# Sixteen row buffers and a deeper expert pipeline, paid for with nine prefetched batches

## The chip, the cores and the metric

The kernel runs on one core of a Trainium2 chip. The metric is the device time of one execution in microseconds (us), lower is better. Engines by their names in the profile: PE (matrix products and transposes; PEld is its weight loads, PEldq its sequencer), DVE and ACT (elementwise work), POOL (here mostly indirect DMAs), SP (issues DMAs).

## The reference

All arrays are float32. There are 32 batches of 256 tokens with 256 features. The first half is a two-way cross-attention, the second half a mixture of 16 experts with the best 4 for each token:

```
x = x + xattn(layernorm(x), ctx)          # 8 heads of 64, both directions, then Wout and bout
h = layernorm(x).reshape(-1, 256)         # 8192 tokens
probs = softmax(h @ gate_w.T); w, idx = top_k(probs, 4); w = w / sum(w)
g, u = h @ w1[e], h @ w3[e]               # for each chosen expert e, 256 -> 128
y_e = (silu(g) * u) @ w2[e]               # 128 -> 256
out = x + sum over the 4 chosen experts of w_e * y_e
```

## The kernel before, in words

The program has three stages. Every engine has its own instruction stream, and semaphores tie them together; there is no planner, and the order on each engine is written out by hand.

**Attention.** A loop over the batches. For each token it also routes: the normalised row is written four times into a DRAM table `x_rows`, one copy in the region of each chosen expert, with the index of its place in `y_rows` in an extra column D. The row after the attention (the "middle row") goes to `mid_rows`.

**Experts.** The rows are worked through in groups of 256 that all belong to one expert. There are always 144 groups (`GROUPS`). A table in SBUF, `table_row`, gives each group's first row and its expert. For group j:

- SP `load_group` (L447 to L450) reads the first row from the table and loads the group's 256 rows into `xg[j % LOADS]`. `next_group` (L454) does so for the later groups: it first waits until PE has transposed the group that held the buffer (`xg_t`) and until that group's results have been written out (`y_sent`), since POOL's write takes its row indices from column D of the same buffer.
- PE transposes the rows into `p_xt` (L1368, 4 transposes).
- ACT copies them to `xgT_hi` (L749), DVE subtracts to get the rounding rest `xgT_lo` (L1059). A product of two split operands takes three passes (`PASSES`): hi by hi, hi by lo, lo by hi.
- PE reads the expert's number from the table (`expert_of`, L1355, a load into a register of its sequencer) and multiplies by the gate and up weights into `p_gu` (L1379, 12 matmuls). `expert_of` stands between the transposes and these matmuls.
- ACT takes the tanh (L734), DVE makes silu(g) * u with two instructions (L1044, L1047), PE transposes it into `p_at` (L1389, 2 transposes), ACT and DVE split that (L739, L1053).
- PE multiplies by the down weights into `p_y` (L1397, 6 matmuls), ACT copies the result to one of four `y_out` buffers (L744), POOL writes it to `y_rows` with two indirect DMAs of 128 rows (`return_group`, L573).

PE's 24 instructions that use the array belong, in step j of its stream, to four groups: transposes of j+1, gate and up of j, second transposes of j-1, down of j-2. Each of PE's buffers in PSUM, and `xgT`, `gated`, `actT` in SBUF, exists twice. `stage_b` (L356) writes the steps of the first 8 groups (and those ahead of them) in line, then a hardware loop (`Fori`, L360) whose body holds 8 steps, then the last 8 groups and the steps behind them in line. The loop has 16 passes.

**Output.** When all of `y_rows` is written, SP loads for each batch the four expert rows of every token (`y_in`, 4 buffers, L481), DVE adds them with their weights onto the middle rows `z[b]` (L1073, 8 instructions a batch), and ACT issues the store of the batch (L756). The middle rows of the first 24 batches (`Z_AHEAD`) are loaded during the expert stage, one after each of SP's loads for groups 8 to 31 (L470); those of the last 8 are loaded beside their `y_in` (L483).

Space: the prefetched middle rows `z_ahead` lie where the raw late weights (`late_slots`) lay before; `late_lo` counts the pieces of those that DVE has used up.

Of the kernel before, what the change touches and what calls it, by code (L numbers as in the profile page):

```python
# [6 lines left out]
F32 = mybir.dt.float32  # L7
# [38 lines left out]
def xattn_moe_kernel(nc, x, ctx, Wq1, Wk1, Wv1, Wq2, Wk2, Wv2, alpha_attn, Wout, bout,  # L46
# [25 lines left out]
    LOADS = 8  # L72
    Z_AHEAD = 24
# [11 lines left out]
    with ExitStack() as stack:  # L85
# [76 lines left out]
        with ExitStack() as later:  # L162
            with ExitStack() as loading:
                late_slots = [sb(f"late_slot{i}", [P, PIECE], stack=loading)[:, :] for i in range(E // 2 + E // 4)]

            z_ahead = [sb(f"z_ahead{i}", [P, ST, D], stack=later) for i in range(Z_AHEAD)]
            wgu_lo = sb("wgu_lo", [P, E, KT, 2, I], F32R, later)
# [3 lines left out]
            xg = [sb(f"xg{i}", [P, 2, ROW], stack=later) for i in range(LOADS)]  # L171
# [12 lines left out]
            ends = plan("ends", [P, E])  # L184
            past = plan("past", [P, TC, E])
            pastn = plan("pastn", [P, TC, E])
            texp = plan("texp", [P, TC])
            tstart = plan("tstart", [P, TC])
            trow = plan("trow", [P, TC])
            table = plan("table", [P, 2, TC])  # L190
            base_i = plan("base_i", [P, E], I32)
        with ExitStack() as last:
            sb("z_held", [P, Z_AHEAD * ST * D], stack=last)
# [196 lines left out]
        def _(sp):  # L390
# [75 lines left out]
            sp.wait_ge(late_lo, LATE)  # L466
# [114 lines left out]
        def _(act):  # L581
# [147 lines left out]
            def group(j, r):  # L729
                if exists(j - 1):  # L730
                    i = (r + 1) % 2
                    act.wait_ge(gu_done, j)
                    wait(act, act_t, j - 2)
                    act.activation(gated[i][:, :, :], p_gu[:, i, :, 0:I], ACT.Tanh, scale=0.5).then_inc(tanh_done, 1)  # L734
                if exists(j - 2):
                    i = r % 2
                    act.wait_ge(act_t, j - 1)
                    wait(act, down_done, j - 3)
                    act.copy(flat(actT[i][0][:, :, :]), p_at[:, i, 0:2 * P]).then_inc(actT_hi, 1)  # L739
                if exists(j - 3):  # L740
                    i, o = (r + 1) % 2, (r + 1) % 4
                    act.wait_ge(down_done, j - 2)
                    wait(act, y_sent[o], 8 * (j - 3 - o))
                    act.copy(flat(y_out[o][:, :, :]), flat(p_y[:, i, :, :])).then_inc(y_set, 1)  # L744
                if exists(j + 1):
                    i = (r + 1) % 2
                    act.wait_ge(xg_t, j + 2)
                    wait(act, gu_done, j)
                    act.copy(flat(xgT[i][0][:, :, :, :]), flat(p_xt[:, i, :, :, :])).then_inc(xgT_hi, 1)  # L749

            stage_b(act, group, before=1, after=3)


# [7 lines left out]
        def _(dve):  # L761
# [277 lines left out]
            def group(j, r):  # L1039
                if exists(j - 1):  # L1040
                    i = (r + 1) % 2
# [7 lines left out]
                if exists(j - 2):  # L1049
                    i = r % 2  # L1050
                    dve.wait_ge(actT_hi, j - 1)
                    wait(dve, down_done, j - 3)
                    dve.tensor_tensor(flat(actT[i][1][:, :, :]), p_at[:, i, 0:2 * P],  # L1053
                                      flat(actT[i][0][:, :, :]).bitcast(F32), ALU.subtract).then_inc(actT_lo, 1)
                if exists(j + 1):
                    i = (r + 1) % 2
                    dve.wait_ge(xgT_hi, j + 2)
                    wait(dve, gu_done, j)
                    dve.tensor_tensor(flat(xgT[i][1][:, :, :, :]), flat(p_xt[:, i, :, :, :]),  # L1059
                                      flat(xgT[i][0][:, :, :, :]).bitcast(F32), ALU.subtract).then_inc(xgT_lo, 1)  # L1060
            stage_b(dve, group, before=1, after=2)
# [17 lines left out]
        def _(pe):  # L1079
# [279 lines left out]
            def group(j, r):  # L1359
                if exists(j - 2) and r < 2:  # L1360
                    experts[(r - 2) % LOADS] = expert_of(j - 2)
                if exists(j + 1):
                    i = (r + 1) % 2
                    pe.wait_ge(xg_in[(r + 1) % LOADS], xg_loads(j + 1, r + 1))
                    wait(pe, xgT_lo, j)
                    for n in range(2):
                        for k in range(KT):
                            mm = pe.transpose(p_xt[:, i, n, k, :], xg[(r + 1) % LOADS][:, n, k * P:(k + 1) * P], ident[:, :])  # L1368
                    mm.then_inc(xg_t, 1)
                if exists(j):  # L1370
                    i = r % 2
# [12 lines left out]
                if exists(j - 1):  # L1384
                    i = (r + 1) % 2
                    pe.wait_ge(act_set, j)
                    wait(pe, actT_lo, j - 2)
# [3 lines left out]
                if exists(j - 2):  # L1391
                    i = r % 2
                    pe.wait_ge(actT_lo, j - 1)
                    wait(pe, y_set, j - 3)
                    for n in range(2):
                        for m, (h, a) in enumerate(PASSES):
                            mm = pe.matmul(p_y[:, i, n, :], actT[i][h][:, n, :],  # L1397
                                           wdn[a][:, bass.ds(experts[(r - 2) % LOADS], 1), :].rearrange("p e d -> p (e d)"),
# [7 lines left out]
            stage_b(pe, group, before=1, after=2)  # L1406
# [25 lines left out]
```

## Time and profile before

| | |
|---|---|
| median of 3 runs | 2078.9 us (2078.42 to 2081.09) |
| the profiled execution, its own time | 2082.6 us |
| its span (first to last instruction) | 2080.8 us |
| PE busy in the span | 1866.5 us (90%) |
| mean granted clock of PE | 0.955 |

The profile is of one execution. Times in it count from the start of the span. The attention runs to about 1531 us, the experts from there to about 1965 us, the output from there to the end. The granted clock is a share of PE's full speed.

### The profile page before, as it was taken

To read this page: it belongs to the slowest core of one execution; us is meant where nothing else is said; L and a number is where in the kernel's file an instruction comes from. 1 tells how busy PE (TensorE), PEld (TensorE's weight loads), DVE (VectorE), ACT (ScalarE), POOL (GpSimd) and SP (SyncE) were. 2 spreads that over 40 slices of the span, in tenths; PEclk is the share of its full clock that TensorE was granted. 3 is DMA by queue.
4 is the path that set the end of the run, shared out by engine and by line. 5 is a ranking of instruction groups with operands and counts; after the bars stand their busy time and mean duration, and the time that the engine had idled before them with its cause. 6 is when DMAs were issued, how large, how long until landed. Compare 5 with 4: busy or idle time off the path is not lost.

```text
span 2080.8 us, 52464 instructions
## 1 busy us (share of the span) xinstructions
PE 1866.5 (90%) x15782; PEld 1649.6 (79%) x15783; DVE 1395.6 (67%) x3205; ACT 1247.3 (60%) x3605; POOL 1224.3 (59%) x1683
## 2 busy tenths in 40 slices
PE   5899999999999999999999999999659999999600
PEld 4688888888888888888888888888449999999600
DVE  4376776666677666677776677766556666666598
ACT  3666667666667666666766666666425565556300
POOL 2266666666666667666666666667546666666500
PEclk9899999999999999999999999999869999999855
DMA  3312111112111111111111111111568666666599
GB/s 114 107 48 66 46 51 46 54 51 67 53 51 46 48 51 54 51 36 41 36 46 42 50 36 41 36 43 41 155 188 264 202 179 183 186 177 185 192 411 361
DMA packets 159062, 214.92 MB, mean 103 GB/s; under 512 B 24480, under 2 KB 131632, under 8 KB 158768
## 3 DMA queue, kind: packets, MB, share of 16 engines
q1 hardware_dynamic: 123952, 132.08, 21.2%
q0 software_dynamic: 26112, 71.86, 9.3%
q10 hardware_dynamic: 8960, 10.52, 1.5%
q8 instruction: 18, 0.29, 0.1%
q14 instruction: 20, 0.16, 0.0%
HBM read 117.28 MB, written 101.38 MB: 105 GB/s over the span
## 4 chain that ended last, share of the span: by engine, by line
PE 78%; DVE 7%; DMA 6%; POOL 3%; issue 3%; ACT 2%; SPq 0%; DVEq 0%; POOLq 0%; ACTq 0%
PE p_av L1199 11%; PE p_pt L1179 10%; PE p_gu L1379 10%; PE p_s L1162 10%; PE p_s L1103 9%; PE p_x L1103 5%; PE p_y L1397 4%; PE p_x L1232 4%; DVE z_ahead L1073 4%; PE p_s L1113 3%; DMA x_rows<-routed,slot_i 3%; PE p_xt L1368 3%; PE p_av L1103 2%; PE p_pt L1103 2%; POOL x_rows L518 1%
## 5 line engine op out<-in xcount | busy, mean ns | idle before, releaser
L526 POOL TENSOR_TENSOR probs<-probs,inv 128x256 f32<-128x256 f32 x1024 | 596.5, 613 | 378.8 <-DVE inv L885 378.1
L631 ACT ACTIVATE probs<-p_s,nmx 128x256 f32<-128x256 f32 x1024 | 473.1, 483 | 59.3 <-PE p_pt L1179 42.1
L878 DVE TENSOR_REDUCE nmx<-p_s 128x4 f32<-128x1024 f32 x256 | 312.1, 1219 | 142.4 <-PE p_s L1162 142.4
L573 POOL DMA_INDIRECT y_rows<-y_out,xg x288 | 276.2, 959 | 159.6 <-issue 102.9
L518 POOL DMA_INDIRECT x_rows<-routed,slot_i x256 | 262.3, 1024 | 148.9 <-DVE target L870 88.9
L1179 PE MATMUL p_pt<-ident,probs 128*128 128x128 f32 x2048 | 292.5, 279 | 6.6 <-POOL probs L526 4.1
L1199 PE MATMUL p_av<-probsT,val 128*64 128x256 f32 x2048 | 256.1, 390 | 8.7 <-DVE probsT L773 6.2
L1179 PEld LDWEIGHTS p_pt<-ident,probs 128*128 128x128 f32 x2048 | 229.9, 142 | 39.8 <-issue 9.2
L619 ACT COPY probsT<-p_pt 128x512 f32<-128x512 f32 x256 | 151.3, 591 | 166.6 <-PE p_pt L1179 166.6
L631 ACT ACTIVATION_READ_ACCUMULATOR probs<-p_s,nmx 128x1 f32 x1024 | 219.6, 214 | 0.0
L1199 PEld LDWEIGHTS p_av<-probsT,val 128*64 128x64 f32 x2048 | 135.8, 138 | 84.6 <-issue 23.8
L773 DVE COPY probsT<-p_pt 128x512 f32<-128x512 f32 x256 | 175.9, 687 | 37.3 <-PE p_pt L1179 34.6
L1379 PE MATMUL p_gu<-wgu_hi,xgT_hi 128*128 x576 | 175.5, 305 | 7.4 <-DVE gated L1047 6.0
L1162 PE MATMUL p_s<-kT_hi,qT_hi 64*128 64x256 f32 x1024 | 159.7, 308 | 7.7 <-ACT probs L631 6.3
L1379 PE MATMUL p_gu<-wgu_hi,xgT_lo 128*128 x576 | 163.2, 283 | 0.0
L1379 PE MATMUL p_gu<-wgu_lo,xgT_hi 128*128 x576 | 162.1, 281 | 0.0
L1103 PE MATMUL p_s<-rowsT_hi,wp_hi 128*128 128x256 f32 x512 | 152.2, 297 | 0.0
L1059 DVE TENSOR_TENSOR xgT_lo<-p_xt,xgT_hi 128x512 fp32r<-128x512 f32 x144 | 99.6, 692 | 73.5 <-ACT xgT_hi L749 73.5
L1162 PE MATMUL p_s<-kT_lo,qT_hi 64*128 64x256 f32 x1024 | 145.9, 282 | 0.0
L1162 PE MATMUL p_s<-kT_hi,qT_lo 64*128 64x256 f32 x1024 | 145.2, 280 | 0.0
L1103 PE MATMUL p_s<-rowsT_lo,wp_hi 128*128 128x256 f32 x512 | 144.5, 282 | 0.0
L1103 PE MATMUL p_s<-rowsT_hi,wp_lo 128*128 128x256 f32 x512 | 144.4, 282 | 0.0
(194 smaller groups left out, 4945.3 us busy)
## 6 DMA issues: line engine op xcount, KB each, us to landing
xg<-x_rows SPq DMA_DIRECT2D x144, 257.0 KB, 3.3
y_in<-y_rows SPq DMA_DIRECT2D x32, 1024.0 KB, 8.3
rows<-in_ctx_dram SPq DMA_DIRECT2D x32, 256.0 KB, 2.7
x_in<-in_x_dram SPq DMA_DIRECT2D x32, 256.0 KB, 2.8
mid_rows<-x_mid SPq DMA_DIRECT2D x32, 256.0 KB, 2.2
z_ahead<-mid_rows SPq DMA_DIRECT2D x24, 256.0 KB
out_dram<-z_ahead ACTq DMA_DIRECT2D x24, 256.0 KB, 8.4
y_rows<-y_out,xg POOLq DMA_INDIRECT x288
```

What stands on the lines that cost most here:

```text
L518: pool.indirect_dma_start(x_rows, bass.IndirectOffsetOnAxis(ap=slot_i[:, t, k:k + 1], axis=0), routed[:, t, k, :], None).then_inc(rows_sen ...
L526: pool.tensor_tensor(pr[:, h, t, :], pr[:, h, t, :], rc[:, g:g + 1].to_broadcast([P, S]), ALU.mult).then_inc(normed_p, 1)
L573: pool.indirect_dma_start(y_rows, bass.IndirectOffsetOnAxis(ap=xg[r][:, i, D:D + 1].bitcast(I32), axis=0), y_out[r % 4][:, i, :], None).th ...
L619: act.copy(flat(probsT[u % 2][:, 0, :, :]), p_pt[:, 0, :]).then_inc(pt_out_a, 1)
L631: act.activation(probs[u % 2][:, h, t, :], p_s[:, 2 * (u % 2) + h, t * S:(t + 1) * S], ACT.Exp, bias=nmx[u % 2][:, g:g + 1], accum_out=sum ...
L773: dve.tensor_copy(flat(probsT[u % 2][:, 1, :, :]), p_pt[:, 1, :]).then_inc(pt_out_b, 1)
L878: dve.tensor_reduce(nmx[i][:, :], p_s[:, 2 * i:2 * i + 2, :].rearrange("p h (t k) -> p (h t) k", t=ST), AX.X, ALU.max, negate=True).then_i ...
L1103: mm = pe.matmul(proj_bank(n)[:, j * S:(j + 1) * S], wp[a][:, w, k, c:c + P], rowsT[w // 3][r][:, k, :], start=(i == 0), stop=(i == 5))
L1162: mm = pe.matmul(p_s[:, 2 * d + h, t * S:(t + 1) * S], qT[d][q][r:r + HEAD_DIM, p, t * P:(t + 1) * P], kT[d][k][r:r + HEAD_DIM, p, :], sta ...
L1179: mm = pe.transpose(p_pt[:, h, k * S + t * P:k * S + (t + 1) * P], probs[u % 2][:, h, t, k * P:(k + 1) * P], ident[:, :])
L1199: mm = pe.matmul(p_av[r:r + HEAD_DIM, 0:S], val[d][:, k, c:c + HEAD_DIM], probsT[u % 2][:, h, k, :], start=(d == 0 and k == 0), stop=(d == ...
L1379: mm = pe.matmul(p_gu[:, i, n, :], xgT[i][h][:, n, k, :], wgu[a][:, bass.ds(experts[r], 1), k, :, :].rearrange("p e g i -> p (e g i)"), st ...
```

## The change

- `LOADS` goes from 8 to 16: sixteen row buffers `xg`, and `stage_b`'s loop body holds 16 steps. The steps in line ahead of the loop are those of 16 groups, those behind it too, and the loop has 7 passes.
- `Z_AHEAD` goes from 24 to 15. Eight of the row buffers and the 15 `z_ahead` lie where the late weights lay, so SP waits for `late_lo` after its first 8 loads instead of ahead of the prefetch.
- PE's step j now holds: transposes of j+2, gate and up of j, second transposes of j-2, down of j-4. The number of the expert is read again for the down product in 4 steps of the loop body instead of 2.
- ACT's step j: `xgT_hi` of j+1, tanh of j-1, `actT_hi` of j-3, `y_out` of j-5 (before: tanh of j-1, `actT_hi` of j-2, `y_out` of j-3, `xgT_hi` of j+1). DVE's step j: `xgT_lo` of j+1, the two gating instructions of j-1, `actT_lo` of j-3 (before: gating of j-1, `actT_lo` of j-2, `xgT_lo` of j+1).
- POOL's code is the same but for the length of the loop body. No buffer but `xg` is added, and no operation is added to or taken from the work on a group.

```
-    LOADS = 8
-    Z_AHEAD = 24
+    LOADS = 16
+    Z_AHEAD = 15
...
+            xg_more = [sb(f"xg{i}", [P, 2, ROW], stack=later) for i in range(LOADS // 2, LOADS)]
             z_ahead = [sb(f"z_ahead{i}", [P, ST, D], stack=later) for i in range(Z_AHEAD)]
...
             for r in range(LOADS):
+                if r == LOADS // 2:
+                    sp.wait_ge(late_lo, LATE)
                 load_group(r, r)
...
-                sp.wait_ge(y_sent[r % 4], 32 * (2 * q + r // 4 - 1))
+                sp.wait_ge(y_sent[r % 4], 32 * (LOADS // 4 * (q - 1) + r // 4 + 1))
...
-            for q in range(1, Z_AHEAD // LOADS + 1):
-                for r in range(LOADS):
-                    next_group(q, r)
-                    load_z(LOADS * (q - 1) + r, z_back)
-            with sp.Fori(Z_AHEAD // LOADS + 1, GROUPS // LOADS) as q:
+            for r in range(LOADS):
+                next_group(1, r)
+                if r < Z_AHEAD:
+                    load_z(r, z_back)
+            with sp.Fori(2, GROUPS // LOADS) as q:
...
# ACT, group(j, r): the block of j + 1 moves to the front; behind it
-                if exists(j - 2):
+                if exists(j - 3):
                     act.copy(flat(actT[i][0][:, :, :]), p_at[:, i, 0:2 * P]).then_inc(actT_hi, 1)
-                if exists(j - 3):
+                if exists(j - 5):
                     act.copy(flat(y_out[o][:, :, :]), flat(p_y[:, i, :, :])).then_inc(y_set, 1)
...
# PE, group(j, r)
-                if exists(j + 1):
-                    pe.wait_ge(xg_in[(r + 1) % LOADS], xg_loads(j + 1, r + 1))
-                    wait(pe, xgT_lo, j)
+                if exists(j + 2):
+                    pe.wait_ge(xg_in[(r + 2) % LOADS], xg_loads(j + 2, r + 2))
+                    wait(pe, xgT_lo, j + 1)
...
-                if exists(j - 1):
-                    pe.wait_ge(act_set, j)
-                    wait(pe, actT_lo, j - 2)
+                if exists(j - 2):
+                    pe.wait_ge(act_set, j - 1)
+                    wait(pe, actT_lo, j - 3)
...
-                if exists(j - 2):
-                    pe.wait_ge(actT_lo, j - 1)
-                    wait(pe, y_set, j - 3)
+                if exists(j - 4):
+                    pe.wait_ge(actT_lo, j - 3)
+                    wait(pe, y_set, j - 5)
...
-            stage_b(pe, group, before=1, after=2)
+            stage_b(pe, group, before=2, after=4)
```

## Rows read from the trace of the kernel before

**Rows 1.** The page: busy time by engine; a DMA queue (packets, MB, share).

```profile
PE 1866.5 (90%) x15782; PEld 1649.6 (79%) x15783; DVE 1395.6 (67%) x3205; ACT 1247.3 (60%) x3605; POOL 1224.3 (59%) x1683
...
q8 instruction: 18, 0.29, 0.1%
```

**Rows 2.** Stretches: length, busy PE, PEld, DVE, ACT, POOL; clock, DMA share, GB/s.

```profile
1535.00:1948.00 413.00, 404.97 (x3380) 396.23 (x3380) 263.80 (x564) 242.53 (x563) 264.71 (x276) 0.99 0.66 193
...
2000.00:2020.00 20.00, 0.00 (x0) 0.00 (x0) 20.00 (x51) 0.00 (x0) 0.00 (x0) 0.50 1.04 413
```

**Rows 3.** PE in order of time: start, us, what; some steps of the expert stage.

```profile
1542.90 0.60 PE L1368 MATMUL p_xt<-ident,xg 128*128 128x128 f32 x4
...
1771.02 0.60 PE L1368 MATMUL p_xt<-ident,xg 128*128 128x128 f32 x4
...
1773.38 0.38 PE L1389 MATMUL p_at<-ident,gated 128*128 128x128 f32 x2
1773.51 0.36 PE L1397 MATMUL p_y<-wdn_hi,actT_hi 128*128 x1
...
1774.31 0.60 PE L1368 MATMUL p_xt<-ident,xg 128*128 128x128 f32 x4
...
1869.90 0.60 PE L1368 MATMUL p_xt<-ident,xg 128*128 128x128 f32 x4
...
1886.63 0.60 PE L1368 MATMUL p_xt<-ident,xg 128*128 128x128 f32 x4
...
1949.95 0.60 PE L1368 MATMUL p_xt<-ident,xg 128*128 128x128 f32 x4
...
1952.74 0.28 PE L1379 MATMUL p_gu<-wgu_hi,xgT_hi 128*128 x1
```

**Rows 4.** DVE in order of time, one step of the expert stage and the last batch.

```profile
1766.75 0.69 DVE L1059 TENSOR_TENSOR xgT_lo<-p_xt,xgT_hi 128x512 fp32r<-128x512 f32 x1 [0.41 <-ACT xgT_hi L749]
...
2074.98 3.26 DVE L1073 SCALAR_TENSOR_TENSOR z<-y_in,share,z 128x256 f32<-128x256 f32 x8 [0.33 <-DMA z<-mid_rows]
```

**Rows 5.** PE's sequencer, lines L1355, L360: count, ns min/median/max, first to last start.

```profile
L1355 PEldq TENSOR_LOAD <-table_row x179: 295/306/836, 1535.8 to 1953.9; - x179
...
L1355 PEldq TENSOR_LOAD <-table_row x1: 300/300/300, 1767.7 to 1767.7; - x1
...
L1355 PEldq TENSOR_LOAD <-table_row x2: 302/304/307, 1769.9 to 1770.9; - x2
...
L360 PEldq COMPARE_BRANCH  x1: 207/207/207, 1769.5 to 1769.5; - x1
```

**Rows 6.** The chain that ended last: start, us, what; in two stretches.

```profile
1714.57 3.12 DMA y_rows<-y_out,xg
...
1718.53 2.88 DMA xg<-x_rows
...
1721.47 0.66 PE p_xt L1368 x4
...
1970.57 76.10 DVE z_ahead L1073 x192
```

**Rows 7.** What SP's queue waited for in the expert stage: us, times, longest.

```profile
SPq L448 <- DMA y_rows<-y_out,xg: 201.4, 110, 10.9
```

**Rows 8.** POOL in order of time, the end of the expert stage.

```profile
1954.28 0.96 POOL L573 DMA_INDIRECT y_rows<-y_out,xg  x1 [0.56 <-issue]
...
1961.87 0.96 POOL L573 DMA_INDIRECT y_rows<-y_out,xg  x1 [0.30 <-issue]
1963.13 0.96 POOL L573 DMA_INDIRECT y_rows<-y_out,xg  x1 [0.30 <-issue]
```

**Rows 9.** ACT in order of time, the same stretch.

```profile
1952.29 0.37 ACT L739 CAST actT_hi<-p_at 128x256 fp32r<-128x256 f32 x1
1952.94 0.59 ACT L744 COPY y_out<-p_y 128x512 f32<-128x512 f32 x1 [0.28 <-PE p_y L1397]
```

**Rows 10.** DMA issues: engine, count, KB each, median us to landing.

```profile
z<-mid_rows SPq DMA_DIRECT2D x8, 256.0 KB, 11.8
```

More of the change, by code:

```diff
@@ L164, in xattn_moe_kernel @@
                 late_slots = [sb(f"late_slot{i}", [P, PIECE], stack=loading)[:, :] for i in range(E // 2 + E // 4)]
+            xg_more = [sb(f"xg{i}", [P, 2, ROW], stack=later) for i in range(LOADS // 2, LOADS)]
             z_ahead = [sb(f"z_ahead{i}", [P, ST, D], stack=later) for i in range(Z_AHEAD)]
+            sb("late_rest", [P, PIECE * len(late_slots) - LOADS * ROW - Z_AHEAD * ST * D], stack=later)
             wgu_lo = sb("wgu_lo", [P, E, KT, 2, I], F32R, later)
@@ L170, in xattn_moe_kernel @@
             wdn = [wdn_hi, wdn_lo]
-            xg = [sb(f"xg{i}", [P, 2, ROW], stack=later) for i in range(LOADS)]
+            xg = [sb(f"xg{i}", [P, 2, ROW], stack=later) for i in range(LOADS // 2)] + xg_more
             xgT = [[sb(f"xgT_hi{i}", [P, 2, KT, P], F32R, later), sb(f"xgT_lo{i}", [P, 2, KT, P], F32R, later)]
@@ L192, in xattn_moe_kernel @@
         with ExitStack() as last:
-            sb("z_held", [P, Z_AHEAD * ST * D], stack=last)
+            sb("z_held", [P, LOADS * ROW + Z_AHEAD * ST * D], stack=last)
             y_in = [sb(f"y_in{i}", [P, ST, TOP_K, D], stack=last) for i in range(4)]
@@ L729, in group @@
             def group(j, r):
+                if exists(j + 1):
+                    i = (r + 1) % 2
+                    act.wait_ge(xg_t, j + 2)
+                    wait(act, gu_done, j)
+                    act.copy(flat(xgT[i][0][:, :, :, :]), flat(p_xt[:, i, :, :, :])).then_inc(xgT_hi, 1)
                 if exists(j - 1):
@@ L734, in group @@
                     act.activation(gated[i][:, :, :], p_gu[:, i, :, 0:I], ACT.Tanh, scale=0.5).then_inc(tanh_done, 1)
-                if exists(j - 2):
-                    i = r % 2
-                    act.wait_ge(act_t, j - 1)
-                    wait(act, down_done, j - 3)
+                if exists(j - 3):
+                    i = (r + 1) % 2
+                    act.wait_ge(act_t, j - 2)
+                    wait(act, down_done, j - 4)
                     act.copy(flat(actT[i][0][:, :, :]), p_at[:, i, 0:2 * P]).then_inc(actT_hi, 1)
-                if exists(j - 3):
-                    i, o = (r + 1) % 2, (r + 1) % 4
-                    act.wait_ge(down_done, j - 2)
-                    wait(act, y_sent[o], 8 * (j - 3 - o))
+                if exists(j - 5):
+                    i, o = (r + 1) % 2, (r - 5) % 4
+                    act.wait_ge(down_done, j - 4)
+                    wait(act, y_sent[o], 8 * (j - 5 - o))
                     act.copy(flat(y_out[o][:, :, :]), flat(p_y[:, i, :, :])).then_inc(y_set, 1)
-                if exists(j + 1):
[L746 to L751, printed above, removed]
+            stage_b(act, group, before=1, after=5)
             for b in range(B):
@@ L1039, in group @@
             def group(j, r):
+                i = (r + 1) % 2
+                if exists(j + 1):
+                    dve.wait_ge(xgT_hi, j + 2)
+                    dve.tensor_tensor(flat(xgT[i][1][:, :, :, :]), flat(p_xt[:, i, :, :, :]),
+                                      flat(xgT[i][0][:, :, :, :]).bitcast(F32), ALU.subtract).then_inc(xgT_lo, 1)
                 if exists(j - 1):
-                    i = (r + 1) % 2
                     dve.wait_ge(tanh_done, j)
@@ L1048, in group @@
                                       ALU.mult).then_inc(act_set, 1)
-                if exists(j - 2):
-                    i = r % 2
-                    dve.wait_ge(actT_hi, j - 1)
-                    wait(dve, down_done, j - 3)
+                if exists(j - 3):
+                    dve.wait_ge(actT_hi, j - 2)
                     dve.tensor_tensor(flat(actT[i][1][:, :, :]), p_at[:, i, 0:2 * P],
                                       flat(actT[i][0][:, :, :]).bitcast(F32), ALU.subtract).then_inc(actT_lo, 1)
[L1055 to L1061, printed above, removed]
+            stage_b(dve, group, before=1, after=3)
             for b in range(B):
@@ L1397, in group @@
                             mm = pe.matmul(p_y[:, i, n, :], actT[i][h][:, n, :],
-                                           wdn[a][:, bass.ds(experts[(r - 2) % LOADS], 1), :].rearrange("p e d -> p (e d)"),
+                                           wdn[a][:, bass.ds(experts[(r - 4) % LOADS], 1), :].rearrange("p e d -> p (e d)"),
                                            start=(m == 0), stop=(m == 2))
```

14 lines of the change are left out of this document (4 added, 10 removed).

## The prediction

> **What bounds the kernel now.** I read the page first, for the engines: PE is busy in 90% of the span [rows 1]. Then the stretches. In the expert stage PE is busy in 405 of 413 us at a clock of 0.99, while DVE, ACT and POOL have under 265 us of work each [rows 2]; in the output PE does nothing, DVE is never idle and the DMA engines are at a share of 1.04 with 413 GB/s [rows 2]. So the change touches two stages with different limits, and each has to be priced by its own.
>
> Then PE in order of time. A regular step of the expert stage takes 2.788 us: six steps lie between 1869.90 and 1886.63 [rows 3]. From step 2 (1542.90) to step 142 (1949.95) there are 140 steps in 407.05 us [rows 3]. At the regular pace they would take 390.4. So 16.7 us are lost there, and this is all that a better order can win on PE, since the 24 array instructions of a group stay.
>
> Where they are lost: the first step of a pass of the loop goes from 1771.02 to 1774.31, 3.29 us, so 0.50 too long [rows 3]. There are 16 such starts and this is one of the short ones; at 0.50 each they make 8.0. The other 8.7 are scattered over steps whose rows came late or whose table load was slow. PE's sequencer shows why a step has so little to spare. It reads the expert's number between the transposes and the gate and up matmuls, and before that it stands at the wait for `xgT_lo` of the group whose buffers it wants. DVE ends that subtraction at 1766.75 + 0.69 = 1767.44 [rows 4]; the table load is issued only then, at 1767.7, and takes 0.30 [rows 5], so it ends at 1768.0, some 0.2 us ahead of the step's transposes (1771.02 less one step is 1768.23). At the start of a pass there are also a branch (1769.5) and a second table load (1770.9) [rows 5]; that one ends at 1771.2, 0.2 behind the transposes of 1771.02 [rows 3]. That swing of 0.4 is nearly the 0.50. The loads of the whole stage go from 0.295 to 0.836 us [rows 5]: each slow one is a stall as well.
>
> The second cause is in the chain of waits. A scatter to `y_rows` lands at 1714.57 + 3.12 = 1717.69, SP issues the next load into that row buffer at 1718.53, it takes 2.88, and PE's transposes start at 1721.47, the moment it lands [rows 6]. With 8 buffers SP stood waiting for a scatter 110 times, 201.4 us in all [rows 7]; each refill is near its deadline.
>
> **The change part by part.**
>
> *Deeper steps on PE, ACT and DVE.* After the change the wait ahead of PE's transposes is for a group whose subtraction was done most of a step earlier. The latest thing that gate and up of j needs is the gating of j-2. By the new order DVE does xgT_lo (0.69), then two gating instructions. ACT and DVE can begin when gate and up of j-1 ends, 0.93 us before step j (second transposes and down take 1774.31 - 1773.38 [rows 3]). I estimate ACT's copy and tanh and DVE's two gating instructions, 0.4 to 0.7 us each, with their waits at 2.3 us, so that gating of j-1 ends some 1.4 us into step j, and the matmuls that need it, gate and up of j+1, start 3.1 us into it. The sequencer, which now meets its last wait after the table load and not before, then has about 1.7 us in hand where it had 0.2. A second load and a branch (under 1 us together by [rows 5]) and a load of 0.836 fit into that. So I take nearly all stalls to go: 16.7 less 0.5 that I leave for single slow loads, **-16.2 us**. Bounds: all 16.7 on one side; on the other the 7 starts of a pass that are left keep 0.50 each and some slow loads stay, 10.8 (the rival below).
>
> ACT, DVE and POOL have to keep up with 2.788 us: their work of 242 to 265 us over 144 groups is 1.7 to 1.8 each [rows 2]. For POOL the gaps belong to it: back to back a group takes it (1961.87 - 1954.28) / 3 = 2.53 [rows 8]. That is under the step, so it costs nothing while PE sets the pace.
>
> *Sixteen row buffers.* From the transposes of a group to those of the next one in its buffer there are 8 steps now, and its result is copied out 4 steps after its transposes; after the change these are 16 and 7. So a scatter and a refill have 9 steps where they had 4, five (13.9 us) more. Nothing of the 201.4 us of waiting then reaches PE; the gain is inside the 16.2. The first 16 loads go out back to back; the new wait for `late_lo` holds SP behind nothing, as PE waits for the same count before its first transposes. Cost 0; without that cover it would delay only groups 8 and later, which have 8 steps of time.
>
> *The fill.* PE does the transposes of group 2 ahead of gate and up of group 0 and not after it. The work is the same and PE has no gap there: 0.
>
> *The drain.* This is what the deeper order costs. When gate and up of the last group starts (1952.74 [rows 3]), ACT copies the result of the fourth group from the end (1952.94 [rows 9]) and POOL starts on it at 1954.28, 1.54 us after 1952.74; three groups of 2.53 later the last one starts, at 1961.87, so 9.13 after 1952.74 [rows 8]. POOL goes without gaps there: it sets the end. After the change the copy at that point is of the sixth group from the end. It stands behind one more copy of 0.37 [rows 9], and POOL is through with the group before at about 2.0 us; five groups follow: 2.0 + 5 x 2.53 = 14.65. That is 5.5 more. PE reaches that point earlier, as it has left two down products and one pair of transposes for later: 2 x 0.80 + 0.13 = 1.73 (1773.38 to 1774.31 [rows 3]). **+3.8 us**; between 3.3 (without the copy) and 4.3.
>
> *Nine batches fewer ahead.* They are read in the output stage. DVE adds the first 24 batches in 76.10 us, 3.17 each, from 1970.57 to 2046.67 [rows 6]. The last 8, whose middle rows are read beside them, end at 2074.98 + 3.26 = 2078.24 [rows 4], 3.95 each, and each of their loads takes 11.8 us to land [rows 10]. Nine batches at the difference of 0.78: 7.0. By bytes: 9 x 256 KB are 2.36 MB, at 413 GB/s [rows 2] 5.7 us, and nothing hides them, as the engines are full. I take **+6.5**, nearer to the measured batches. In the expert stage those reads go away where the DMA share is 0.66 [rows 2]: nothing to gain.
>
> Sum: -16.2 + 3.8 + 6.5 = **-5.9 us**. On the profiled execution's own 2082.6 that is 2076.7. That execution is 3.7 above the median of the runs, and I set the difference against the median: 2078.9 - 5.9 = **2073.0**. Its own range by the bounds: 2071 to 2076.
>
> **The rivals.**
>
> *The starts of a pass still stall.* If the sequencer's time in hand is less than I reckon, 7 x 0.50 stay, and with them some of the slow loads, 2.4: the gain is 10.8, the sum -0.5, the time 2078.4. For it: the branch and the loads are real work. Against it: the time in hand.
>
> *The number of passes is all that helps.* If PE's losses are its sequencer's own and have nothing to do with late rows or `xgT_lo`, the change does not do what it says; only 9 starts go, 4.5 us: -4.5 + 10.3 = +5.8, so 2084.7, slower. Against it: the table load at 1767.7 follows the end of the subtraction [rows 4, 5].
>
> *The new body does not stay in PE's instruction store.* It holds 16 x 48 array instructions, 768. The queue for instructions moved 18 packets in the whole span, 0.29 MB [rows 1]; at 0.1% of 16 engines a packet is some 1.8 us. If each of 7 passes began with one such fetch, that is 13 us more: +7, so 2086, slower; it decides from 1.4 us a pass (10.1 us by which the change else would be 0.2% faster to slower). Against it: the attention's body holds (15782 - 144 x 24) / 32 = 385 matmuls and as many weight loads [rows 1], 770, and its 28 passes left no more than those 18 packets. The Trainium skill, "Runtime: NRT & Kernel Launch", section on instruction fetch mechanics, states that a taken branch to a page outside the current two-page window has to fetch that page before it goes on. By that rule both bodies would fetch at every pass; the 18 packets disagree, and the same section gives PE a larger store of 2048 instructions.
>
> *The extra reads are hidden.* If DVE's 3.17 us a batch were the only limit of the output, the 6.5 would fall away: -12.4, 2066.5. Against it: DVE waits for `z` even ahead of the last batch [rows 4], and for each of the 7 before it.
>
> **How the numbers follow.** About 0.2% (4.2 us) is what a measurement of this kernel can tell from no change. Chances: the forecast 0.58, starts that still stall 0.20, passes alone 0.05, instruction fetches 0.06, hidden reads 0.05, anything else 0.06. The forecast is faster by over 0.2% but for its upper end (0.54 of 0.58); with the hidden reads and a part of the rest, faster 0.61. Within 0.2% are the stalls that stay and that end: 0.27. Slower 0.12. The range reaches over the forecast and the stalls that stay: 2070.5 to 2079.5.
>
> **What would show it.** Steps of 2.79 us without exceptions, also where a pass starts; no chain through `xg` loads; SP's waits for scatters short of their deadline. At the end five and a half groups of POOL behind the last gate and up. In the output 15 batches of 3.17 and 17 of about 3.9. I am wrong if steps longer than 2.8 us remain, if POOL sets the pace in the stage, or if instruction packets grow with the passes.

## The result, and the profile after

| | before | after |
|---|---|---|
| median of 13 runs each, us | 2077.8 (2074.46 to 2081.09) | 2073.39 (2070.40 to 2076.72) |
| ratio after to before | | 0.9979 (95%: 0.9971 to 0.9988) |
| profiled execution, own time, us | 2082.6 | 2074.48 |
| its span, us | 2080.8 | 2072.7 |

The change gains 4.4 us. The two profiled executions are 8.1 us apart, and 3.6 of these have nothing to do with the change: the first transposes of the expert stage begin at 1534.33 before and at 1530.74 after, and in the other kernels run for this study, which leave everything ahead of that stage alone, they begin between 1526.88 and 1532.59. So I count from those first transposes on. All numbers of this table are differences of starts in the traces (the output, and with it the sum, ends with the end of DVE's last instruction):

| us | first transposes to last gate and up | to the last scatter | to DVE's first output | output | all |
|---|---|---|---|---|---|
| before | 418.41 | 10.39 | 7.44 | 107.66 | 543.90 |
| after | 401.36 | 15.99 | 7.44 | 114.58 | 539.37 |
| difference | -17.05 | +5.60 | 0 | +6.92 | -4.53 |

The sum of this table, -4.5, is that of the medians, -4.4. Three large terms nearly cancel; the views show each.

The page (busy time by engine; the instruction queue) and the two stretches (length, busy PE, PEld, DVE, ACT, POOL; clock, DMA share, GB/s), after:

```profile
PE 1856.4 (90%) x15782; PEld 1646.2 (79%) x15783; DVE 1383.1 (67%) x3205; ACT 1249.7 (60%) x3605; POOL 1226.3 (59%) x1683
...
q8 instruction: 24, 0.39, 0.1%
```

```profile
1535.00:1948.00 413.00, 403.74 (x3447) 402.28 (x3445) 254.24 (x574) 249.02 (x574) 275.78 (x287) 0.99 0.64 190
2000.00:2020.00 20.00, 0.00 (x0) 0.00 (x0) 17.26 (x43) 0.00 (x0) 0.00 (x0) 0.50 1.05 407
```

PE's busy share says almost nothing here: 90% as before [rows 1], and in the stage 404 of 413 us as before [rows 2], since the second stretch now also holds the end of the stage. What tells is the number of matmuls in the same 413 us, 3447 and not 3380. In the output DVE, never idle in this stretch before [rows 2], now works 17.3 of 20 us, with the DMA engines still full.

PE in order of time, after (start, us, what): the fill, a step at the start of a pass, and the end.

```profile
1530.74 1.09 PE L1368 MATMUL p_xt<-ident,xg 128*128 128x128 f32 x4 [17.71 <-DMA xg<-x_rows]
1532.12 1.12 PE L1368 MATMUL p_xt<-ident,xg 128*128 128x128 f32 x4 [0.30 <-DMA xg<-x_rows]
1534.39 1.12 PE L1368 MATMUL p_xt<-ident,xg 128*128 128x128 f32 x4 [1.16 <-DMA xg<-x_rows]
1535.36 0.57 PE L1378 MATMUL p_gu<-wgu_hi,xgT_hi 128*128 x1
...
1544.82 0.60 PE L1368 MATMUL p_xt<-ident,xg 128*128 128x128 f32 x4
...
1667.65 0.60 PE L1368 MATMUL p_xt<-ident,xg 128*128 128x128 f32 x4
1668.00 0.36 PE L1378 MATMUL p_gu<-wgu_hi,xgT_hi 128*128 x1
...
1926.97 0.60 PE L1368 MATMUL p_xt<-ident,xg 128*128 128x128 f32 x4
...
1932.10 0.28 PE L1378 MATMUL p_gu<-wgu_hi,xgT_hi 128*128 x1
```

From 1544.82 to 1926.97 there are 137 steps in 382.15 us, 2.789 each, where before 140 took 407.05 [rows 3]. At 2.788 us they would take 382.0: what was 16.7 us of loss is 0.2. The step at 1667.65 is the first of a pass, and its gate and up follows its transposes after 0.35 us as anywhere. In this stretch the view of waits lists none of PE's. But at the fill PE stands 1.16 us ahead of the third group's transposes, and gate and up of group 0 stands behind them.

What SP waited for in the stage (us, times, longest), after:

```profile
SPq L451 <- DMA y_rows<-y_out,xg: 176.3, 96, 7.0
```

SP still waits for scatters, 176 us where it was 201 [rows 7]; none of it reaches PE. A sum of waits on a queue that is not the bound is no loss.

POOL at the end of the stage, after (start, us, what), and the chain that ended last from there:

```profile
1946.83 0.96 POOL L577 DMA_INDIRECT y_rows<-y_out,xg  x1 [0.31 <-issue]
1948.09 0.96 POOL L577 DMA_INDIRECT y_rows<-y_out,xg  x1 [0.30 <-issue]
```

```profile
1948.09 2.40 DMA y_rows<-y_out,xg
...
1950.58 4.92 DMA y_in<-y_rows
```

DVE in the output, after (start, us, what; idle time before it, and what ended that):

```profile
1955.53 47.59 DVE L1073 SCALAR_TENSOR_TENSOR z_ahead<-y_in,share,z_ahead 128x256 f32<-128x256 f32 x120 [17.56 <-DMA y_in<-y_rows]
2003.26 3.25 DVE L1073 SCALAR_TENSOR_TENSOR z<-y_in,share,z 128x256 f32<-128x256 f32 x8
2007.24 3.26 DVE L1073 SCALAR_TENSOR_TENSOR z<-y_in,share,z 128x256 f32<-128x256 f32 x8 [0.72 <-DMA z<-mid_rows]
...
2066.87 3.25 DVE L1073 SCALAR_TENSOR_TENSOR z<-y_in,share,z 128x256 f32<-128x256 f32 x8 [0.59 <-DMA z<-mid_rows]
```

The last group's first scatter starts 14.73 us after the last gate and up (1946.83 less 1932.10), against 9.13 before [rows 3, 8]. The output starts at 1955.53. DVE runs without a gap through the 15 batches that were read ahead (120 instructions, 47.59 us, 3.17 a batch, until 2003.12); then it waits for `z` ahead of one batch after another. The last DVE instruction ends at 2070.12, so the other 17 batches take 67.0 us, 3.94 each.

### The profile page after: what moved, and what is told of

Same layout as the page of the kernel before. It is cut to its first block, busy times and chain, and to the rows that moved or that the text cites. A ratio compares the mean times of both kernels' runs of the same rounds, so it can differ in the third digit from the quotient of the medians.

```text
span 2072.7 us, 51812 instructions
## 1 busy us (share of the span) xinstructions
PE 1856.4 (90%) x15782; PEld 1646.2 (79%) x15783; DVE 1383.1 (67%) x3205; ACT 1249.7 (60%) x3605; POOL 1226.3 (59%) x1683
## 4 chain that ended last, share of the span: by engine, by line
PE 76%; DMA 7%; DVE 5%; POOL 5%; issue 4%; ACT 2%; SPq 0%; DVEq 0%; POOLq 0%; ACTq 0%
PE p_av L1199 11%; PE p_pt L1179 10%; PE p_s L1162 10%; PE p_s L1103 9%; PE p_gu L1378 8%; PE p_x L1103 4%; PE p_y L1394 4%; PE p_x L1232 4%; DMA x_rows<-routed,slot_i 3%; DMA z<-mid_rows 3%; PE p_xt L1368 3%; PE p_s L1113 2%; PE p_av L1103 2%; PE p_pt L1103 2%; POOL y_rows L577 2%
## 5 line engine op out<-in xcount | busy, mean ns | idle before, releaser
L738 ACT CAST xgT_hi<-p_xt 128x512 fp32r<-128x512 f32 x144 | 84.5, 587 | 173.8 <-PE p_gu L1378 145.8
```

## The experiments

Each kernel was profiled once, and its stretches are counted as above; the times are medians beside runs of the kernel before on the same chip. For every kernel the difference that the stretches give and that of the medians agree within 2.5 us. The runs are from three chips, with medians of the kernel before of 2078.4, 2078.4 and 2074.7 us, so across them compare the ratios.

### The new order with 8 row buffers

The kernel before, and in it the blocks of PE, ACT and DVE of the kernel after:

```
+ PE:  transposes j+2, gate and up j, p_at j-2, down j-4
+ ACT: xgT_hi j+1, tanh j-1, actT_hi j-3, y_out j-5
+ DVE: xgT_lo j+1, gating j-1, actT_lo j-3
  LOADS = 8, Z_AHEAD = 24
```

> The kernel before with the new step order of PE, ACT and DVE, but with its 8 row buffers, 18 passes and 24 batches ahead. My theory: the order alone can't be had with 8 buffers. A buffer's next transposes then come two steps after the step that holds its group's down product; two steps would have to hold the rest of that step (2.79 us) and copy, scatter, refill (0.9 + 0.4 + 1.3 + 3.1 + 0.8 + 2.9 = 9.4 us), so a step takes some 6 us and not 2.79: about 2500 us (2350 to 2650). Rival, that the order alone gives the gain and the buffers are idle room: 2078 - 16 + 4 = 2066 us.

Measured: 2667.87 us, ratio 1.284 (1.282 to 1.287). The chain that ended last, one turn of it, and the stretch (columns as above):

```profile
2003.47 1.11 PE p_xt L1364 x4
2004.58 2.47 PE p_gu L1374 x12
...
2008.33 0.60 ACT y_out L749
...
2009.68 0.27 POOL y_rows L573
...
2010.95 2.41 DMA y_rows<-y_out,xg
...
2014.19 2.94 DMA xg<-x_rows
2017.12 0.12 issue
2017.24 1.11 PE p_xt L1364 x4
```

```profile
1560.00:2530.00 970.00, 534.82 (x3233) 501.37 (x3233) 239.04 (x537) 233.02 (x538) 256.97 (x268) 0.74 0.27 79
```

The chain is the one expected: result, scatter, refill, transposes. One turn takes 13.77 us (2017.24 less 2003.47) for two steps, 6.9 a step, where I had reckoned 6.1, and the time lies above the range that I had given (2350 to 2650). PE stands idle in nearly half of the stretch, its granted clock is 0.74 there, and in the first step of a turn its own matmuls are slower (gate and up 2.47 us in this chain; in the kernel after 1.50). So the order cannot be had without more buffers; that they belong together is shown. The rival falls.

### The old order with 16 row buffers

The kernel after, with the three blocks put back to those of before (16 buffers, 7 passes of the loop, 15 batches ahead):

```
- PE, ACT, DVE: the order of the kernel after
+ PE, ACT, DVE: the order of the kernel before
  LOADS = 16, Z_AHEAD = 15
```

> The kernel after (16 row buffers, 9 passes, 15 batches ahead) with the step order of before. My theory, that PE's sequencer at the wait for xgT_lo is the larger part: the late rows go, but each of the 7 starts of a pass of the loop still loses 0.5 to 0.6 us and slow table loads still stall, so 140 steps keep 6 to 10 us over 390.4; no longer drain; the output is 7 longer: 2074 to 2079 us. Rival, that row buffers and fewer passes are all of it: the stage loses under 2 us, and the time is 2078 - 16 + 7 = 2069 us.

Measured: 2072.35 us, ratio 0.9976 (0.9967 to 0.9985); the kernel after has 0.9979 (0.9971 to 0.9988). The stretch to the last gate and up is 405.96 us, the drain 10.40, the output 114.19. So buffers and fewer passes alone make this stretch 12.5 us shorter; the deeper order takes another 4.6 off it and pays 5.6 in the drain. Of the stalls, 140 steps keep 5.4 us, less than the 6 to 10 of my theory and more than the rival's 2. From the first transposes to the end this kernel needs 537.90 us, 1.5 fewer than the kernel after. By the times the two are equal.

Here all steps but those around the start of a pass are regular. The view of PE's waits counts 7 stalls ahead of gate and up. One of them, at the start of a pass; PE in order of time, and then PE's sequencer (line L363 is the loop's branch, L1359 the table load; count, ns min/median/max, first to last start):

```profile
PE p_gu L1383 <- DVE gated L1051: 2.2, 7, 0.5
```

```profile
1667.08 0.60 PE L1372 MATMUL p_xt<-ident,xg 128*128 128x128 f32 x4
1667.44 0.36 PE L1383 MATMUL p_gu<-wgu_hi,xgT_hi 128*128 x1
...
1669.86 0.60 PE L1372 MATMUL p_xt<-ident,xg 128*128 128x128 f32 x4
1670.84 0.39 PE L1383 MATMUL p_gu<-wgu_hi,xgT_hi 128*128 x1 [0.38 <-DVE gated L1051]
```

```profile
L363 PEldq COMPARE_BRANCH  x1: 208/208/208, 1668.4 to 1668.4; - x1
...
L1359 PEldq TENSOR_LOAD <-table_row x1: 466/466/466, 1668.8 to 1668.8; - x1
...
L1359 PEldq TENSOR_LOAD <-table_row x1: 306/306/306, 1669.9 to 1669.9; - x1
```

The row blames DVE's gating. But gate and up needs only the gating of two groups before, and that was done at 1667.65. The transposes of 1669.86 are on time; between them and gate and up PE waits for its own sequencer, which reads two table entries in this step, and gate and up starts 0.6 us after the end of the second load. Slow loads by themselves don't stall: this kernel's 162 loads go up to 0.761 us, and no step in the middle of a pass is long.

### The table load ahead of the wait

The kernel before, one line moved. It now stands ahead of both waits in front of the transposes, the one for rows (`xg_in`) and the one for `xgT_lo`:

```
+                if exists(j):
+                    experts[r] = expert_of(j)
                 if exists(j + 1):
                     pe.wait_ge(xg_in[(r + 1) % LOADS], xg_loads(j + 1, r + 1))
                     wait(pe, xgT_lo, j)
...
-                    experts[r] = expert_of(j)
                     pe.wait_ge(xgT_lo, j + 1)
```

> The kernel before with one line moved: PE reads a group's expert number ahead of the transposes of the next group and so ahead of the wait for xgT_lo, not behind it. My theory: the sequencer's time in hand grows by 0.5 us a step; the scattered stalls from slow loads go, the starts of a pass shrink from 0.6 to 0.2 us or less, late rows stay: the stage gains 9 to 14 us with no longer drain or output, so 2064 to 2069 us. Rival, that the losses are late rows and the passes themselves: no change, 2078 us.

Measured: 2075.17 us, ratio 0.9983 (0.9973 to 0.9993). The stretch to the last gate and up is 412.79 us, 5.6 shorter, with drain and output as before. PE's waits from 1535 to 1948 (us, times, longest):

```profile
PE p_xt L1370 <- issue: 6.7, 16, 0.7
PE p_xt L1370 <- DMA xg<-x_rows: 0.8, 1, 0.8
```

Nearly all of the scattered stalls went, as expected. The 16 starts did not: each of them now stands ahead of the transposes, since both loads do. My expectation for the starts was wrong, and with it the time that I had expected (2064 to 2069 us).

### The second load behind gate and up

The run with the old order and 16 buffers, and beside it the kernel before with its 8 buffers; in both the same two lines are moved:

```
-                if exists(j - 2) and r < 2:
-                    experts[(r - 2) % LOADS] = expert_of(j - 2)
                 if exists(j + 1):
...
                     mm.then_inc(gu_done, 1)
+                if exists(j - 2) and r < 2:
+                    experts[(r - 2) % LOADS] = expert_of(j - 2)
                 if exists(j - 1):
```

> The step order of before with 16 row buffers, as in the run of that name, but the second table load of the first two steps of a pass stands behind gate and up and not at the start of the step. My theory, that the 0.5 us of a pass start is the second load on PE's sequencer (0.3 us, with its register work about 0.6): the starts shrink to 0.1 us or less, the stage loses under 1.5 us where it lost 4.7, 2069 us. Rival, that the branch and the change of code themselves are the stall: the starts keep 0.45 us or more, 2072 us.

> The kernel before with two lines moved and nothing else: the second table load of the first two steps of a pass stands behind gate and up. Theory as the runs so far leave it (the second load is the pass start, late rows of 8 buffers are the rest): the 16 starts of 0.5 to 0.6 us go, some 6 to 7 us of scattered stalls stay, no longer drain or output: 2078.4 - 9.5 = 2069 us (2067 to 2071). Rival, that late rows are at the starts as well, and the starts only need 16 buffers to be cured: starts of 0.4 us stay, 2075 us or more.

Measured with 16 buffers: 2068.27 us, ratio 0.9949 (0.9931 to 0.9967). The stretch to the last gate and up is 401.12 us, as short as after the change, and the drain 10.41. The same pass start, PE in order of time:

```profile
1666.93 0.60 PE L1370 MATMUL p_xt<-ident,xg 128*128 128x128 f32 x4
1667.29 0.36 PE L1381 MATMUL p_gu<-wgu_hi,xgT_hi 128*128 x1
```

Gate and up follows after 0.36 us and not 0.98. The stall of a pass start was the second table load; the branch and the change of code cost PE nothing once it is away. This is shown.

With 8 buffers: 2068.32 us, ratio 0.9970 (0.9958 to 0.9981). The stretch is 409.49, 8.9 shorter. No start of a pass stalls as a rule; what stays is some 8 us, scattered, the longest 1.02 us in one step. So the change's 16.5 us are two things of nearly equal size: the starts, which the place of one load decides, and rows that come near their deadline, which need more buffers or an earlier table load.

How late rows stall PE although its transposes are on time can be read from the trace of the kernel before. PE's sequencer works in order: it waits for the rows of the next group, passes on the transposes, and only then reads the table for gate and up. Here is the step whose rows come late in the chain [rows 6]; PE's sequencer, and PE:

```profile
L1355 PEldq TENSOR_LOAD <-table_row x1: 298/298/298, 1721.6 to 1721.6; - x1
...
1722.43 0.38 PE L1379 MATMUL p_gu<-wgu_hi,xgT_hi 128*128 x1 [0.30 <-issue]
```

The rows land at 1718.53 + 2.88 = 1721.41 [rows 6], the load starts behind them, and gate and up 0.55 us after the load's end at 1721.88. By the semaphores that mark the landing, the load starts 0.1 to 0.2 us after the rows in 42 of the 96 steps of the loop that are not among the first two of a pass. 13 of the 14 such steps that are longer than 2.85 us are among these 42, and 11 of the 14 loads took the usual 0.30 us, so it is the rows and not the loads that were late. With the old order and 16 buffers the rows are there 13 us and more ahead of the transposes, and no load waits for them.

### Sixteen batches ahead

```
-    Z_AHEAD = 24
+    Z_AHEAD = 16
```

> The kernel before with 16 batches read ahead and not 24, nothing else. Nine fewer were priced at 6.5 us (7.0 by the measured batches, 5.7 by bytes): eight fewer give +6.2 or +5.1, so 2083 to 2084 us, all of it behind the last scatter. Rival, that the extra reads are hidden: no change, 2078 us.

Measured: 2083.87 us, ratio 1.0029 (1.0017 to 1.0041). The output takes 113.38 us where it took 107.66: 5.7 for eight batches, 0.72 each. The rest of the table is as before within 0.4 us, so the fewer reads beside the expert stage do not relieve PE. The rival of hidden reads falls.

### Gate and up first in the fill

The kernel after, but in step 0 gate and up of group 0 stands ahead of the transposes of group 2:

```
+ if j == 0: gate and up of j, then transposes of j+2
```

> The kernel after, but in the first step PE does gate and up of group 0 ahead of the transposes of group 2. Theory: the transposes stand 1.16 us at the wait for the third load, and gate and up of group 0 stands behind them; without that the stretch from the first transposes to gate and up of group 2 (10.1 us) is 1.0 to 1.9 us shorter, and the last scatter comes so much earlier counted from the first transposes. Rival, that the loads or the slower clock set the fill anyway: no change of that stretch. (One round: the stretch of the trace decides, not the time.)

Measured: 2071.48 us, ratio 0.9970 (0.9955 to 0.9986). From the first transposes to gate and up of group 2 it takes 8.61 us and not 10.11; to the last gate and up 400.08 and not 401.36. The fill had cost 1.3.

### The down product one step earlier

The kernel after, with less depth at the back (DVE's actT subtraction also goes ahead of its gating, so that it is in time):

```
- PE: down j-4    ACT: y_out j-5    DVE: xgT_lo, gating, actT_lo
+ PE: down j-3    ACT: y_out j-4    DVE: xgT_lo, actT_lo, gating
```

> The kernel after with the down product one step earlier (of group j-3 and not j-4; copied out of j-4 and not j-5), everything else as it is. My theory, that each step of depth behind gate and up costs one group of POOL in the drain (2.53 us, less 0.80 that PE saves): 1.7 to 2 us fewer behind the last gate and up, 2071.5 us, if no step grows. Rival, that the actT subtraction then comes too late for PE: steps over 2.79 us, 0.1 us each is 14 us, slower than 2080 us.

Measured: 2075.96 us, ratio 0.9987 (0.9975 to 0.9999). The drain is 13.28 us, 2.71 shorter, so a step of depth is one group of POOL. But to the last gate and up it takes 405.53: the starts of a pass stall again. One of them:

```profile
1714.62 0.66 PE L1368 MATMUL p_xt<-ident,xg 128*128 128x128 f32 x4
1715.81 0.39 PE L1378 MATMUL p_gu<-wgu_hi,xgT_hi 128*128 x1 [0.53 <-DVE xgT_lo L1047]
```

Neither theory named that. Regular steps did not grow. The trace shows what holds PE's sequencer there. Ahead of the loop's branch it waits for the down product's operand `actT_lo`. DVE's row of it and the branch on PE's sequencer, in this kernel and then in the kernel after:

```profile
1712.38 0.42 DVE L1051 TENSOR_TENSOR actT_lo<-p_at,actT_hi 128x256 fp32r<-128x256 f32 x1
...
L363 PEldq COMPARE_BRANCH  x1: 207/207/207, 1713.2 to 1713.2; - x1
```

```profile
1663.42 0.41 DVE L1059 TENSOR_TENSOR actT_lo<-p_at,actT_hi 128x256 fp32r<-128x256 f32 x1
...
L363 PEldq COMPARE_BRANCH  x1: 208/208/208, 1665.7 to 1665.7; - x1
```

The branch follows the end of `actT_lo` by 0.4 us here and by 1.8 us in the kernel after. Counted from the start of the gate and up ahead of it, the branch comes after 0.98 to 1.05 us in all seven passes here, after 0.43 to 0.46 in the kernel after and 0.91 to 0.95 in the kernel before. So what the deeper order gives the starts is half a us at this wait, and the earlier down product takes it away. That points to the down product and not to the later gating; no run has the order on DVE alone.

### The later batches in freed row buffers

The kernel after; SP reads the middle rows of 16 more batches into the row buffers once the last groups in them are scattered (12 ahead of the output, four beside its first batches):

```
+            z = z_ahead + [t[:, :, 0:D] for t in xg] + [...]
...
+            for r in range(LOADS - 4):
+                wait_alone(sp, xg_t, GROUPS - LOADS + r + 1)
+                sp.wait_ge(y_sent[r % 4], 32 * ((GROUPS - LOADS) // 4 + r // 4 + 1))
+                row_z(r)
```

> The kernel after, with the middle rows of 16 more batches read into the row buffers as these come free at the end of the expert stage, so that one batch of 32 is left to read in the output. My theory, that the output pays 0.72 to 0.78 us for each batch read beside it (measured: 5.7 us for 8, 6.9 for 9): 16 fewer give 11.5 to 12.5 us, so the output takes 102 us and not 114.6, and the time is 2061 to 2062 us; what comes before the output stays. Rival, that the reads only move into the end of the expert stage and delay its scatters and refills there: the drain grows by up to 10 us (16 x 256 KB at 413 GB/s) and the time stays above 2069 us.

Measured: 2064.57 us, ratio 0.9932 (0.9914 to 0.9950). The output takes 105.57 us and not 114.58, and nothing ahead of it is longer (399.88 and 15.95). So the 12 reads that go out at the end of the expert stage and in the drain are free. The gain is 9.0 us and not 12; for 12 batches that is 0.75 each, as priced, so the four that I left beside the first batches of the output seem to have gained nothing. What is left: by bytes, 32 batches of 1024 KB in and 256 KB out at 412 GB/s (row below) are 101.8 us, and the five reads that are still beside the output come on top (3.2 us by bytes).

### Both kernels' gains without the depth

Old order, 16 buffers, second load behind gate and up, and all other batches in freed row buffers; and the same with 8 buffers (24 batches ahead and 8 in row buffers, the group's own table load ahead of the wait as well):

```
  LOADS = 16, Z_AHEAD = 15, old order
+ second load behind gate and up
+ 17 more batches read ahead or beside batches 4 to 8
```

> The run with the second load behind gate and up (old step order, 16 row buffers, 2068.3 us) and in addition the middle rows of the other 17 batches fetched into freed row buffers, the last five of them beside batches 4 to 8 and not beside the first ones. The reads moved so gave 9.0 us on the kernel after: 2068.3 - 9.0 = 2059 us, and down to 2057 if the first batches no longer wait. Rival, that the shorter drain (10.4 us and not 16) leaves the reads no room: gain under 5 us, above 2063 us.

> The kernel before with 8 row buffers and the old step order, both table loads moved (the group's own ahead of the wait for xgT_lo, the second behind gate and up), and the last 8 batches fetched into the freed row buffers, so that all 32 are there. Theory: early loads left 11.65 us of stall in the stage, 9 of them at the starts, so about 2.5 stay; the output falls from 107.7 to 103 us: 2078.4 - 13.5 - 4.5 = 2060 us. Rival, that late rows come back where the starts no longer hide them: a stage loss of 6 us or more, 2064 us.

Measured: 2056.83 us with 16 buffers, ratio 0.9910 (0.9897 to 0.9923); 2058.25 with 8, ratio 0.9915 (0.9902 to 0.9929). The two differ by less than their intervals. Stretches with 16 buffers: 400.94, drain 10.39, output 105.10; with 8 buffers: 403.34, 10.39, 104.81. Stage and output of the one with 16 (columns as above):

```profile
1535.00:1933.00 398.00, 398.00 (x3413) 397.98 (x3414) 265.44 (x569) 244.38 (x568) 267.54 (x279) 1.00 0.66 202
1965.00:2050.00 85.00, 0.00 (x0) 0.00 (x0) 81.84 (x206) 0.00 (x0) 0.00 (x0) 0.50 1.04 412
```

PE is busy in the whole 398 us: nothing is left to win there by order. The version with 16 buffers beats the kernel before by 0.9% and the kernel of the change by about 0.7% (0.9910 against 0.9979, from different chips).

## Why the prediction came out as it did

The forecast was 2073.0 us, a gain of 5.9; 4.4 us were measured. That the time itself came out at 2073.39 is partly luck: the kernel before went from 2078.9 us in its first 3 runs to 2077.8 in 13, by 1.1 of the 1.5 us that the gain was forecast too large. The size is near, but the gain is credited to the wrong part, the wait that the argument rests on was the wrong one, and two terms were mis-sized: the time in hand and the fill.

**The loss on PE (-16.2): the size held.** 16.5 of the 16.7 us went. **The step "deeper steps on PE, ACT and DVE" failed in the credit that it gave.** It put nearly all of the gain on the order and called that of the buffers "inside the 16.2". Added first, the buffers with their fewer passes make the stretch on PE 12.5 us shorter, and the deeper order 4.6 more; the order without the buffers takes 28% longer. In the whole the order loses: 537.90 us without it, 539.37 with it.

**The wait was read wrongly.** In its regular step the prediction has PE's sequencer stand ahead of the transposes at the wait for `xgT_lo`, until a subtraction that ends at 1767.44. But that one is of the step's own group, which only gate and up needs, behind the load. The transposes need the one of the group before, in the kernel before:

```profile
1763.96 0.69 DVE L1059 TENSOR_TENSOR xgT_lo<-p_xt,xgT_hi 128x512 fp32r<-128x512 f32 x1 [0.41 <-ACT xgT_hi L749]
...
1768.59 0.36 PE L1379 MATMUL p_gu<-wgu_hi,xgT_hi 128*128 x1
```

It ended at 1764.65. What held the sequencer was the other wait, for rows: those of the next group landed at 1767.54 by their semaphore, and the load of 1767.7 [rows 5] followed. In the loop of the kernel before the load starts 2.1 us or more after the `xgT_lo` that the transposes wait for. Nor were 0.2 us in hand in that step: the prediction set the load against the transposes, but gate and up starts at 1768.59, 0.6 us after the load's end at 1768.0, which is about what it needs (next paragraph). With the old order and 16 buffers it is 0.96 to 1.55 us in the middle of a pass.

**The sequencer's time in hand (1.7 us) was too large.** PE's sequencer at line L1355 after the change, first in a regular step, then at the start of a pass:

```profile
L1355 PEldq TENSOR_LOAD <-table_row x1: 302/302/302, 1663.3 to 1663.3; - x1
...
L1355 PEldq TENSOR_LOAD <-table_row x1: 304/304/304, 1667.1 to 1667.1; - x1
```

Gate and up of these steps start at 1665.22 and 1668.00, so 1.6 and 0.6 us after the ends of the loads. 0.6 is also what it was in the stall of the old order, so it is what the sequencer needs after a load: in hand are 1.0 us in a regular step and nothing at the start of a pass. It fitted, but only just. The prediction had set the start of a pass down to branch and second load; the run with that load moved shows that it was the load, and the run with the down product one step earlier that the wait for `actT_lo` ahead of the branch decides whether the two loads fit.

**Scattered stalls (8.7): late rows with the load behind them.** The prediction named late rows and slow loads, each by itself. With 16 buffers loads of up to 0.761 us stall nothing in the middle of a pass; with 8 buffers and the load ahead of the wait for rows nearly all scattered stalls go too (of 8.8 us with the second load moved, 2.8 stay once the group's own load is moved as well).

**The fill (0) failed.** "PE has no gap there" overlooked that the third load lands later than the second, and that PE takes its work in order: 1.16 us of wait, 1.3 by the run that swaps the two.

**The drain (+3.8): right.** POOL's part was 5.5 and measured 5.60; the 14.65 us from last gate and up to the last group's first scatter measured 14.73. The 1.73 that PE leaves for later is in the other column: -17.05 was to be -16.2 - 1.73 = -17.9, and what is missing is the fill's 1.3, less the 0.3 us of PE's loss that went beyond the 16.2.

**The output (+6.5): right, 6.9,** and so was its shape: 15 batches of 3.17 us and 17 of 3.94, where the prediction has "15 batches of 3.17 and 17 of about 3.9".

**The rivals.** That the starts still stall, and that the reads are hidden, are refuted by the steps and by the run with 16 batches ahead. "The number of passes is all that helps" had the right mechanism for the starts (9 of 16 went with the passes) and a wrong sum: it left out the late rows, which the buffers cure, and the starts that the deeper order cures. It gave 2084.7 where 2073.39 were measured. The instruction store: 24 packets where it had been 18 [rows 1], and no stall at the starts of the longer passes (0.35 us from the transposes to gate and up, as anywhere). The rule of the Trainium skill, "Runtime: NRT & Kernel Launch", section "Instruction fetch mechanics", that a taken branch out of the two-page window waits for its page, would have put a wait at each pass; the trace of the kernel after has none. The attention's loop, which the prediction set beside this one, has 29 passes and not 28; the argument stays.

## What to carry to other kernels

Before deepening a pipeline to hide a stall, look what the sequencer itself does in that step, in order, and which wait stands ahead of it: moving one register load to where the queue has time gave more (0.9970) than the deeper order with twice the buffers (0.9979), with no longer drain or output. Each step of depth was paid at the end by about one more group of the engine that drains slowest, here POOL. And a buffer that its loop no longer needs is room for the next stage's reads: these were free at the end of the expert stage and in its drain, and cost 0.7 to 0.8 us a batch in the stage behind it.

## What the runs showed of the hardware

A table load into a register on PE's sequencer took 0.297 to 0.603 us in the kernel after (median 0.303) and 0.296 to 0.761 in the old order with 16 buffers (median 0.337), the same load from the same table; with the same order and 8 buffers the median is 0.306 [rows 5]. Why it is slower with 16 stays open. The Trainium skill, "DMA: Bandwidth & Descriptors", section "Latency and other measured facts", gives about 600 ns as the floor of a `tensor_load`; the loads from this table in SBUF took half of that, and the measurement decides.

The stalls of the new order with 8 buffers cost more than their own length. PE was busy in 55% of the stretch, and the granted clock was 0.74, between its two levels of 1.2 and 2.4 GHz. In the turn shown, PE had stood idle for 6.13 us when the first step began, and from its transposes to the end of its down product that step took 4.50 us, where a step of the kernel after takes 2.95. Those 1.55 us are what a turn of 13.77 us has over the 12.2 worked out from rows at the higher level.
